# A fused LoRA layer and int8 FFN: a new beginning, and the integer product four tiles behind

**Profile.** How to read it: one execution, slowest core, us unless ns; L and a number is a source line. 1 busy time by engine, 2 the same in 40 slices (tenths; PEclk the granted TensorE clock), 3 DMA queues, 4 the chain that set the end, 5 groups by cost and what they waited for, 6 DMA issues and landing times.

```text
span 312.0 us, 5104 instructions
## 1 busy us (share of the span) xinstructions
PE 301.4 (97%) x1494; PEld 216.2 (69%) x1494; DVE 252.6 (81%) x479; ACT 161.9 (52%) x274; POOL 181.2 (58%) x150
## 2 busy tenths in 40 slices
PE   7989999999999999999999999999999999999992
PEld 2465677777777777777777777777777777777751
DVE  1898898888878888887888888788878878887664
ACT  3447465555646554564655456465545646554340
POOL 3425576674665667466566746656584665656314
PEclk9999999999999999999999999999999999999998
DMA  6993315528091542809164270916538091514213
GB/s 159 341 392 151 138 67 187 220 84 321 1 333 70 197 206 84 319 0 326 78 207 196 85 318 0 334 69 191 212 91 312 0 336 67 203 69 160 109 67 137
DMA packets 13353, 53.34 MB, mean 171 GB/s; under 512 B 1440, under 2 KB 3744, under 8 KB 9376
## 3 DMA queue, kind: packets, MB, share of 16 engines
q1 hardware_dynamic: 13344, 53.23, 47.1%
HBM read 36.45 MB, written 16.78 MB: 171 GB/s over the span
## 4 chain that ended last, share of the span: by engine, by line
PE 90%; DVE 5%; DMA 1%; ACT 1%; issue 1%; SPq 0%; DVEq 0%
PE y_ps L258 18%; PE y_ps L261 18%; PE y_ps L264 18%; PE z_ps L284 17%; PE t_ps L276 5%; PE w_ps L231 4%; PE w_ps L233 4%; PE w_ps L232 4%; PE w_ps L224 2%; DMA b_raw<-lora_b_dram 1%; DVE w_lo L470 1%; DVE y_max L487 1%; DVE y_ps L485 1%; DVE f_max L506 1%; ACT q L391 0%
## 5 line engine op out<-in xcount | busy, mean ns | idle before, releaser
L600 POOL TENSOR_TENSOR xt_lo<-xt,xt_hi 128x512 fp32r<-128x512 f32 x60 | 77.0, 1284 | 99.5 <-ACT xt_hi L386 95.5
L258 PE MATMUL y_ps<-w_hi,xt_hi 128*128 128x512 f32 x252 | 99.0, 393 | 0.0
L261 PE MATMUL y_ps<-w_lo,xt_hi 128*128 128x512 f32 x252 | 98.4, 391 | 0.0
L264 PE MATMUL y_ps<-w_hi,xt_lo 128*128 128x512 f32 x252 | 98.3, 390 | 0.0
L609 POOL TENSOR_TENSOR out_sb<-z,x_res 128x512 f32<-128x512 f32 x63 | 80.8, 1285 | 11.7 <-DVE z L500 11.7
L391 ACT ACTIVATE q<-y_ps,y_inv 128x512 f32<-128x512 f32 x64 | 44.1, 690 | 60.9 <-DVE y_inv L493 60.7
L485 DVE TENSOR_TENSOR y_ps<-y_ps,bias_all 128x512 f32<-128x512 f32 x64 | 44.7, 698 | 37.2 <-PE y_ps L264 37.2
L397 ACT ACTIVATE q_t<-t_ps 128x512 bf16<-128x512 int16 x64 | 38.2, 597 | 67.4 <-PE t_ps L276 67.4
L284 PE MATMUL z_ps<-f_q,q_t 128*128 128x512 bf16 x252 | 64.5, 379 | 0.7 <-DVE z L500 0.7
L258 PEld LDWEIGHTS y_ps<-w_hi,xt_hi 128*128 128x128 f32 x252 | 47.3, 188 | 10.7
L261 PEld LDWEIGHTS y_ps<-w_lo,xt_hi 128*128 128x128 f32 x252 | 47.3, 188 | 10.6
(11 more groups left out here) (49 smaller groups left out, 195.2 us busy)
## 6 DMA issues: line engine op xcount, KB each, us to landing
x_res<-x_in_dram SPq DMA_DIRECT2D x16, 1024.0 KB, 6.1
xt<-x_t_dram SPq DMA_DIRECT2D x15, 1024.0 KB, 7.1
out_dram<-out_sb SPq DMA_DIRECT2D x30, 512.0 KB, 3.1
w_base<-w_base_t_dram SPq DMA_DIRECT2D x4, 256.0 KB, 6.1
xt<-x_t_dram SPq DMA_DIRECT2D x4, 256.0 KB, 6.9
f_raw<-ffn_w_t_dram SPq DMA_DIRECT2D x4, 256.0 KB, 7.3
out_dram<-out_sb SPq DMA_DIRECT2D x3, 256.0 KB, 2.6
a_raw<-lora_a_dram SPq DMA_DIRECT2D x1, 256.0 KB, 2.8
```

The lines of the kernel that those rows point to most:

```text
L258: nc.tensor.matmul(ps[:], hi, w_hi[:, s, k], start=(k == 0), stop=False)
L261: nc.tensor.matmul(ps[:], hi, w_lo[:, s, k], start=False, stop=False)
L264: mm = nc.tensor.matmul(ps[:], lo, w_hi[:, s, k], start=False, stop=(k == KC - 1))
L600: nc.gpsimd.tensor_tensor(xt_lo[:, s, k], xt[:, s, k], xt_hi[:, s, k].bitcast(fp32), ALU.subtract).then_inc(xt_lo_set, 1)
```

**Old kernel.**

| | before |
|---|---|
| median of three runs | 312.98 us |
| profiled execution, span | 312.0 us |
| TensorE busy | 301.4 us (97%) |
| VectorE busy | 252.6 us (81%) |
| GpSimd busy | 181.2 us (58%) |
| ScalarE busy | 161.9 us (52%) |
| chain of waits, TensorE's share | 90% |
| quantize (line 391), mean of one | 690 ns |
| copy of a transposed tile (line 397), mean of one | 597 ns |

**Computes.**

```python
# x: 16 batches x 512 tokens x 512, float32; 8 experts of rank 16; W_base 512 x 512; rhs 512 x 512
y   = einsum('btc,oc->bto', x, W_base) + b_base
h   = einsum('btc,erc->bter', x, As)
y  += 2.0 * einsum('bter,eor,be->bto', h, Bs, w)       # w: 16 x 8
ls  = max(absmax(y, axis=2), 1e-12) / 127              # one scale per token
rs  = max(absmax(rhs, axis=0), 1e-12) / 127            # one scale per output column
acc = int8(clip(round(y / ls))) @ int8(clip(round(rhs / rs)))   # int32
out = x + acc * ls * rs
```

**Change tried.** The first batch's weights are folded into four PSUM banks (the two of the transposes and the two of the integer product), and its first tile is computed from split operands like all the others. The loads are on two queues: ScalarE's takes B, the first two token tiles, the bias, and later all loads of tokens and residual; SyncE's takes the rest and the stores. VectorE takes the FFN maxima ahead of the first tile's rows; ScalarE rounds the FFN weights in place in step 1 and splits the second batch's tokens itself. The transposes run two tiles behind the product and the integer product four, both now ahead of the product in a step; the transposed tiles have four buffers. The order of VectorE's and ScalarE's lists changes with it. TensorE warms up with six matmuls and not eight.

```diff
 # SyncE: loads at the start
-a_raw, cond_er, b_raw, w_base[0], xt tile 0, w_base[1:4], xt tile 1, bias_all,
-xt tile 2, f_raw[0:4], xt tile 3, xt[1], x_res[0]
+a_raw, cond_er, w_base[0:4], xt tile 2, f_raw[0:4], xt tile 3, xt[1], x_res[0] in two halves
 # ScalarE: loads at the start
+b_raw, xt tile 0, xt tile 1, bias_all
```

```diff
 # TensorE
+first_ps = [t_ps[0], t_ps[1], z_ps[0], z_ps[1]]
             def first_fold(k):
-                wait(pe, w_eff_set, k - 1)
-                nc.tensor.matmul(w_ps[k % 2][:], a_chunk(a_gated, 0, k), b_raw[:],
+                nc.tensor.matmul(first_ps[k][:], a_chunk(a_gated, 0, k), b_raw[:],
                                  start=True, stop=True).then_inc(folded, 1)
...
                         if folds:
+                            fold(NT * b + NT + t, 1 - s, t, not (first and n < 2))
+                        if first and n == 3:
+                            ffn_weights()
+                            spread_ffn_scale()
...
+                            transposes(j - 2, (t - 2) % NT)
+                        if not (first and s == 0):
+                            if first and n == 4:
+                                pe.wait_ge(f_q_set, 2)
+                            int8_product(j - NT, t)
+                        product(j, b, s, t, first and s == 0)
```

```diff
 # ScalarE
+            def first_weights_hi(k):
+                act.wait_ge(w_eff_set, k + 1)
+                nc.scalar.copy(w_hi[:, 0, k], first_ps[k][:]).then_inc(w_hi_set, 1)
+            def tokens_hi(i, f, s, k):
                 if k == 0:
                     wait(act, xt_in[s], 16 * i + 16 * s)
+                    wait(act, y_mm, f - NT)
...
+            first_tokens_hi(0)
+            first_weights_hi(0)
+            first_weights_hi(1)
+            first_tokens_hi(1)
+            first_weights_hi(2)
+            first_weights_hi(3)
...
                         if first and n == 0:
+                            first_tokens_hi(2)
+                            first_tokens_hi(3)
                         if not (last and s == 1):
+                            tokens_hi(i + s, j + NT, 1 - s, t)
                             weights_hi(j + NT, 1 - s, t)
                         if t == 1 and not last:
                             gated_a_hi(b + 2, s)
+                        if first and n == 1:
+                            round_ffn_weights()
+                        if first and n == 3:
                             take_ffn_weights()
+                        if not (first and n < 2):
+                            take_transposed(j - 2, (t - 2) % NT)
+                        if t == (2 if first and s == 0 else 0) and not last:
+                            load_xt(b + 2, s)
+                        if t == 0 and not (first and s == 0):
+                            load_x(b, s, 1)
+                        if t == 2 and not (last and s == 1):
+                            load_x(b + 1, 1 - s, 0)
+                        if not (first and n == 0):
+                            quantize(j - 1, (t - 1) % NT)
```

```diff
 # VectorE (rows is cut into add_bias, row_max, row_scale and row_inverse)
                         if first and n == 0:
+                            weights(NT, 0)
                             ffn_max(0)
                             weights_lo(NT, 1, 0)
+                            for m in range(1, NB):
+                                ffn_max(m)
                             ffn_scales()
+                            dve.wait_ge(bias_in, 16)
                             continue
+                        add_bias(j - 1, p)
+                        if folds:
                             weights(j + NT, t)
+                        row_max(j - 1, p)
+                        if not (first and s == 0):
...
+                            dequantize(j - NT, t)
+                        row_scale(j - 1, p)
+                        if folds:
+                            weights_lo(j + NT, 1 - s, t)
+                        row_inverse(j - 1, p)
                         if t == 1 and not last:
                             gate_a(b + 2, s)
```

More of the change, by code:

```diff
@@ L33, in adaln_ffn_kernel @@
     MAGIC = 1.5 * 2.0 ** 23
+    H = NT // 2
     assert ER == P and NT == KC == KO == NB == 4 and B % 2 == 0 and B >= 6
@@ L100, in adaln_ffn_kernel @@
         xt_in = [sem(f"xt_in{i}") for i in range(2)]
-        x_in = [sem(f"x_in{i}") for i in range(2)]
+        x_in = [sem(f"x_in{i}") for i in range(4)]
         stored = [sem(f"stored{i}") for i in range(4)]
@@ L120, in adaln_ffn_kernel @@
         z_mm, z_set, out_set = sem("z_mm"), sem("z_set"), sem("out_set")
-        last_out_set, last_stored = sem("last_out_set"), [sem(f"last_stored{t}") for t in range(NT + 1)]
+        last_out_set, last_stored = sem("last_out_set"), [sem(f"last_stored{t}") for t in range(4)]
         block = ctx.enter_context(nc.Block())
@@ L138, in a_chunk, with x_half, first_tile @@
             return t[:, s, k * P:(k + 1) * P]
+        def x_half(b, h):
+            return x[bass.ds(b, 1)].rearrange("b (p t) c -> (b p) t c", t=NT)[:, h * H:(h + 1) * H]
+        def first_tile(t):
+            return x_t[0].rearrange("(p k) t -> p k t", k=KC)[:, :, t * P:(t + 1) * P]
         @block.sync
         def _(sp):
[L143 to L155, removed]
             sp.dma_start(a_raw[:], lora_a).then_inc(a_in, 16)
             sp.dma_start(cond_er[:], cond).then_inc(cond_in, 16)
[L159 to L164, removed]
             w_rows = w_base_t.rearrange("(p k) o -> p k o", k=KC)
@@ L168, in _ @@
                 sp.dma_start(w_base[:, k], w_rows[:, k]).then_inc(w_in[k], 16)
[L169 to L173, removed]
+            sp.dma_start(xt[:, 0, :, 2 * P:3 * P], first_tile(2)).then_inc(xt_first_in[2], 16)
             f_rows = ffn_w_t.rearrange("(n p) k -> n p k", p=P)
@@ L176, in _, with store_two @@
                 sp.dma_start(f_raw[:, n], f_rows[n]).then_inc(f_in[n], 16)
[L177 to L201, removed]
+            sp.dma_start(xt[:, 0, :, 3 * P:4 * P], first_tile(3)).then_inc(xt_first_in[3], 16)
+            sp.dma_start(xt[:, 1], x_t[1].rearrange("(p k) t -> p k t", k=KC)).then_inc(xt_in[1], 16)
+            for h in range(2):
+                sp.dma_start(x_res[:, 0, h * H:(h + 1) * H], x_half(0, h)).then_inc(x_in[h], 16)
+            def store_two(j):
+                b, h = j // NT, (j % NT) // H
+                s = b % 2
+                sp.wait_ge(out_set, j + 1)
+                dst = out[b].rearrange("(p t) n -> p t n", t=NT)
+                sp.dma_start(dst[:, h * H:(h + 1) * H], out_sb[:, s, h * H:(h + 1) * H]
+                             ).then_inc(stored[2 * s + h], 16)
+            for j in range(1, TILES - 2, 2):
+                store_two(j)
             last_rows = out[B - 1].rearrange("(p t) n -> p t n", t=NT)
-            for t in range(NT - 1):
-                sp.wait_ge(out_set, TILES - NT + t + 1)
-                sp.dma_start(last_rows[:, t], out_sb[:, 1, t]).then_inc(last_stored[t], 16)
+            sp.wait_ge(out_set, TILES - 1)
+            sp.dma_start(last_rows[:, NT - 2], out_sb[:, 1, NT - 2]).then_inc(last_stored[0], 16)
             for h in range(2):
@@ L210, in _ @@
                 sp.dma_start(last_rows[:, NT - 1, cols], out_sb[:, 1, NT - 1, cols]
-                             ).then_inc(last_stored[NT - 1 + h], 16)
+                             ).then_inc(last_stored[1 + h], 16)
             for n, s in enumerate(stored):
-                sp.wait_ge(s, 16 * (PAIRS if n < 2 else PAIRS - 1))
-            for s in last_stored:
+                sp.wait_ge(s, 16 * (PAIRS - 1 if n == 3 else PAIRS))
+            for s in last_stored[:3]:
                 sp.wait_ge(s, 16)
@@ L221, in first_fold, with fold @@
             def first_fold(k):
-                wait(pe, w_eff_set, k - 1)
-                nc.tensor.matmul(w_ps[k % 2][:], a_chunk(a_gated, 0, k), b_raw[:],
+                nc.tensor.matmul(first_ps[k][:], a_chunk(a_gated, 0, k), b_raw[:],
                                  start=True, stop=True).then_inc(folded, 1)
-            def fold(f, s, k):
-                wait(pe, w_lo_set, f - 1)
+            def fold(f, s, k, waits):
+                if waits:
+                    wait(pe, w_lo_set, f - 1)
                 ps = w_ps[k % 2]
@@ L258, in product @@
                     nc.tensor.matmul(ps[:], hi, w_hi[:, s, k], start=(k == 0), stop=False)
-                    if new_chunks:
+                    if t == 0:
                         wait(pe, w_lo_set, NT * b + k + 1)
                     nc.tensor.matmul(ps[:], hi, w_lo[:, s, k], start=False, stop=False)
-                    if new_chunks and not by_tile:
+                    if t == 0 and not by_tile:
                         wait(pe, xt_lo_set, NT * b + k + 1)
@@ L278, in transposes @@
                 tr.then_inc(q_transposed, 1)
[L280 to L286, removed]
             def ffn_weights():
@@ L293, in ffn_weights, with int8_product, spread_ffn_scale @@
```

(201 more changed lines are left out.)

35 lines of the change are left out of this document (12 added, 23 removed).

**Forecast.** The prediction took TensorE, busy 97% of the span, to bound the kernel. It added 8.5 us at the start and 8 in the regular part to 313, about 329 us, and gave 328.0, range 316.0 to 335.0.

**Outcome.** New time over old: 1.0749, so slower.

The changed kernel takes 336.98 us (median of four runs, 335.73 to 337.95) against 313.33 us before: a ratio of 1.0749, 95% interval 1.0716 to 1.0783, so 23.65 us slower. The profiled execution has a span of 335.5 us against 312.0.

What follows compares the result with a forecast made beforehand.

Steps and rivals of the forecast that it cites:

- Slower, and by two waits: Whole kernel: one long wait at the beginning and one short wait per batch make it slower; chance of slower 0.87.
- The start: Beginning: first quantize near 30 us, step 4 near 41 against 33.25; about 7.5 us lost, perhaps 1 more for the clock.
- TensorE's wait of some 13 us: Beginning: TensorE, out of work near 17 us, waits some 13 us for the first quantize near 30.
- the clock: Beginning: a lowered clock costs perhaps 1 us on top of the 7.5 us lost.
- The regular part: Step t=1: ScalarE quantizes only after the gated A; about 0.6 us in each of 13 batches, 8 us.
- about 6 us after TensorE's step began: Step t=1: quantized tile ready then, after VectorE's step, gate and three ScalarE passes; transposes want it at 5.2 us.
- its own sum of 329.5: Whole kernel: 313 + 8.5 + 8, written as about 329 us; 328.0 was given.
- What the change was to gain: Beginning only: first tile's product shrinks by about 1 us and the four first folds no longer wait for one another.

**Why the prediction missed its range.**

The main cause of the slowdown is the order of ScalarE's list, which ScalarE works through one entry after the other. At the start a copy that VectorE needs stood in it behind a load, and the first quantize behind the rounding of the FFN weights; in every batch a quantize stood behind the split of the gated A, which VectorE makes last in that step (the multiplication of A by a batch's gates, called the gate below). TensorE's transposes wait for these quantizes. With that order alone changed in both places the kernel took 315.59 us; the changed kernel took 336.98, the kernel before 313.33. So 21.4 of the 23.65 us lost are that order, not the loads on two queues, the four fold banks or the later integer product.

**Slower, and by two waits: held.** The prediction named a long wait at the start and a short one in every batch. TensorE's waits showed these, one of 8.0 us and 13 of 0.87 on average, all transposes waiting for a quantized tile.

**The start: the mechanism held, with 8.5 us forecast and about 9.8 measured.** The forecast let batch 1's tokens land at 19 us and the first quantize come near 30; they landed at 18.98, and it started at 29.07. TensorE's wait of some 13 us was one of 2.2 and one of 8.0, with a fold between them. ScalarE stood in line behind that load while VectorE needed a copy from it. With that copy ahead of the token splits, and nothing else moved, the first quantize started at 25.11 and the kernel took 333.40 us. What was too small was the clock: the forecast had allowed 1 us for it, from no row. The product behind the 8 us wait ran at a granted clock of 0.50 and took 5.30 us, against 2.84 for the next at 1.00: 2.5 us.

**The regular part: the step that failed, in its size.** The forecast had about 0.6 us in each of 13 batches, 8 us. A step with the wait took 5.58 us against 4.56: 1.02 each, 13.3 in all. The mechanism was right: with the quantize ahead of the gated A's split the 13 waits were gone and the kernel took 323.24 us. The size was wrong in the working. The forecast had the quantized tile ready about 6 us after TensorE's step began and wanted at 5.2; that is 0.8 us, and 0.6 was carried on. In the trace the transposes took the tile at 6.29 us (45.67 to 51.96) and wanted it at 5.27 (a step of 4.56 and the fold of 0.71). Most of what is left of the difference is the 0.20 us by which VectorE's part begins behind TensorE's step (45.87 against 45.67), which the sum did not have.

That it was not further off is luck, since two of its terms missed by about the same and against each other. VectorE's list was put at 3.85 us and the gate behind it at 0.48, together 4.33; the list ahead of the gate took 3.29 (45.87 to 49.16) and the gate 1.01, together 4.30. The gate's 0.48 is its usual time in the kernel before. In the changed kernel's order it comes 0.56 us after GpSimd's residual addition has begun (49.16 against 48.60), and that doubles it: with GpSimd held back until the gate is done, it took 0.47, TensorE's step grew by 0.47 us (the transposes 1.18 us after it began and not 0.71) and not by 1.02, and the kernel took 329.78 us. The kernel before had shown a sign of this: its longest gate took 1.27 us, beside a GpSimd operation.

The forecast was 328.0 us (316.0 to 335.0), put 1.5 us below its own sum of 329.5. Of the 9.0 us from there to 336.98 the waits in the batches make up 5.3, the start 1.3 and that step below the sum 1.5; about 0.9 stays, 0.3 of it the kernel before (313.33 against the 313 of the sum).

**What the change was to gain** is small in this trace. TensorE had work without a gap in the regular part before: the 55 steps from the fifth tile's, step 4, to the last one with a fold took 249.71 us (33.25 to 282.96), 4.54 each. With both orders put right they took 250.78 us (31.80 to 282.58), 4.56 each and 1.1 us more in all. The beginning brought no gain either: with the 2.0 us of work that the kernel before had done by then, 31.80 stands for 33.8, against 33.25. Of the 0.8% that stay with both orders put right, the traces thus show steps that are about 0.02 us longer, and about 0.5 us of the start, where the first transposes still waited 3.07 us; why the steps are longer was not tried.

**What to carry to other kernels.**

When an in-order list is rearranged, read for each entry what it waits for and who needs the entries behind it: a copy that others need must not stand behind a load or another engine's last product that only later work wants. A duration taken from a profile holds beside the neighbours it had there; where the change moves an operation next to another engine's, ask what that engine does at that moment; where a row's longest time is far from its median, look what ran beside it. And a wait on the engine that bounds the kernel costs more than its length if the clock falls behind it.

**What the runs showed of the hardware that was not expected.**

A VectorE multiply of 128 x 512 float32 (the gate), from one on-chip tile to another, took 0.47 us with GpSimd idle and 1.01 us when a GpSimd addition was already running. In all 13 cases of the changed kernel it then ended 0.28 to 0.29 us behind that addition. The kernel before had its longest gate in the same way, beside another GpSimd operation:

```profile
22.68 1.04 POOL L630 TENSOR_TENSOR f_diag<-ident,f_step 128x512 f32<-128x512 f32 x1 [3.29 <-DVE f_step L512]
```

```profile
22.73 1.27 DVE L460 TENSOR_SCALAR a_gated<-a_raw,cond_er 128x512 f32<-128x512 f32 x1
```

Here the gate began 0.05 us after GpSimd, in the changed kernel 0.56 us after, and both times it ended 0.28 us behind it. So the time that the two ran side by side gained the gate nothing. VectorE's subtraction with one operand in PSUM (the low part of the weights), at 48.50 us in the changed kernel, ran beside the GpSimd addition from 48.60 and took its usual 0.68 us. The Trainium skill ("SBUF — State Buffer", the section "Who interferes with whom") tells of one pair of ports that VectorE and GpSimd hold in turn, and counts `tensor_scalar` among what can take it, but not an operation with at most one input in SBUF outside the two-port modes. The traces agree in both halves, 1.01 us against 0.47 for the gate and 0.68 for the subtraction, though the runs show durations and not ports.

An added wait made the kernel faster: 7.2 us, by keeping GpSimd's addition, which had time, out of the way of a gate that had none.
